# A group's heads on two halves of TensorE's rows, two f32r pieces for three bf16 pieces at 16 channels, feed-forward stages written out

### Which function is being tuned?

```python
x = x + mhsa(layernorm(x))      # 16 heads of 16 channels, causal
x = x + ffn(layernorm(x))       # silu(x W1') * (x W3'), Walsh-Hadamard transform, W2'
x = x + gqa(layernorm(x))       # 32 query heads of 8 channels over 8 key heads, causal
x = x + ffn(layernorm(x))

# each attention with heads
scores = einsum('bhqd,bhkd->bhqk', Q, K) * scale    # causal: later keys -inf
A = softmax(scores)
out = einsum('bhqk,bhkd->bhqd', A, V) @ Wo
```

### Which lines change?

In the heads stages each of the four heads of a group lies on one half of the 128 rows: heads 0 and 2 on the rows from 0, heads 1 and 3 on the rows from 64, so Q has two slots for four. At 16 channels Q and K are cut into two f32r pieces (three pairs of 16 rows and two rows for the maxima, 50 rows); at 8 channels into three bf16 pieces (six pairs of 8 rows and three, 51 rows). f32r matmuls have at least 256 columns. Chunks of the first scores go through the two heads of a pair in turn. The causal mask of a diagonal tile is added by two matmuls on the half's 64 rows instead of one on 128. The maxima go to Q by one DMA for each piece and half. The projection at 16 channels makes two pieces instead of three. The feed-forward loops are written out, with two output buffers, and the last stage stores its result chunk by chunk; the code of its removed options was not used.

```diff
-PAIRS = [(0, 0), (0, 1), (1, 0), (0, 2), (2, 0), (1, 1)]
-QUAD_LOADS = 2 * len(PAIRS) + 1
+    def rows(self, dh, half=0, maxima=0):
+        return slice(half * (P // 2), half * (P // 2) + len(self.pairs) * dh + maxima)
+    def half(self, h):
+        return h % self.halves
+    def slot(self, h):
+        return h // self.halves
...
+SPLITS = {16: Split(F32R, 2, ((0, 0), (0, 1), (1, 0)), 2), 8: Split(BF16, 3, ((0, 0), (0, 1), (1, 0), (0, 2), (2, 0), (1, 1)), 2)}
...
-                        moved(n, qf[:, n, :])
-                        moved(n, pieces[0][:, slot(n), :]).then_inc(biased, 1)
-                        if n:
-                            second(n - 1)
+                        if two:
+                            moved(n, pieces[0][:, slot(n), :]).then_inc(cast1, 1)
...
+                def low(n):
+                    dve.wait_ge(cast1, n + 1)
+                    free(dve, n)
+                    hi, lo = f(pieces[0][:, slot(n), :]), pieces[1][:, slot(n), :]
...
+                        dve.scalar_tensor_tensor(out=lo, in0=pq[:, n % 2, :], scalar=bias[:, n % nm:n % nm + 1], in1=hi,
+                                                 op0=ALU.add, op1=ALU.subtract).then_inc(cut, 1)
...
-    chunks = [(h, qt, kc) for h in range(4) for qt in range(ST) for kc in range(2)
-              if not causal or kc * CH < (qt + 1) * P]
+    chunks = [(h, qt, kc) for first_head in range(0, 4, hv) for qt in range(ST) for kc in range(2)
+              for h in reversed(range(first_head, first_head + hv)) if not causal or kc * CH < (qt + 1) * P]
...
+    least = 2 * P if split.dt == F32R else P
...
-                    for n, part in enumerate(m_parts):
-                        sp.dma_start(Q[u][mrow + n:mrow + n + 1, :, :], part[:, u, :]).then_inc(m_in, 16)
+                    for half in range(hv):
+                        mine = slice(half * 4 * ST // hv, (half + 1) * 4 * ST // hv)
+                        for n, part in enumerate(m_parts):
+                            row = split.rows(dh, half, n).stop
+                            sp.dma_start(split.words(Q[u][row:row + 1, :, :]),
+                                         split.words(part[mine, u, :])).then_inc(m_in, 16)
...
-                    pe.matmul(s1[:, bank1(q, n), 0:cols], Q[u][0:ROWS, h, qt * P:(qt + 1) * P],
-                              K[u][0:ROWS, h % kh, kc * CH:kc * CH + cols], start=True, stop=True).then_inc(s1_full, 1)
+                    cols, rows, slot = max(least, width(n)), split.rows(dh, split.half(h)), split.slot(h)
+                    pe.matmul(s1[:, bank1(q, n), 0:cols], Q[u][rows, slot, qt * P:(qt + 1) * P],
+                              K[u][rows, slot % split.keys(kh), kc * CH:kc * CH + cols],
+                              start=True, stop=True).then_inc(s1_full, 1)
...
-                        ins = pe.matmul(s2[:, bank, q0:q0 + P], ident_bf[:, :], mask_kq[:, :], start=False, stop=True)
+                        H = P // hv
+                        mine = slice(half * H, (half + 1) * H)
+                        for j in range(hv):
+                            cols = (j + 1) * H
+                            ins = pe.matmul(s2[:, bank, q0:q0 + cols], ident_bf[mine, j, :], mask_kq[mine, j, 0:cols],
+                                            start=False, stop=j == hv - 1)
...
-        py = ph.psum("py", [P, TPC, D])
+        py = [ph.psum(f"py{u}", [P, TPC, D]) for u in range(2)]
...
-                with pe.Fori(0, NCH // 2) as j:
-                    for k in range(2 * E):
-                        hidden(j, k)
-                        if k >= 2:
-                            down(j, k - 2)
-                    down(j, 2 * E - 2)
-                    down(j, 2 * E - 1)
+                for n in range(N):
+                    hidden(n)
+                    if n >= 2:
+                        down(n - 2)
+                down(N - 2)
+                down(N - 1)
...
-        store(nc, X, out)
```

More of the change, by code:

```diff
@@ L12 @@
 from contextlib import ExitStack
+from dataclasses import dataclass
 import concourse.bass as bass
@@ L33 @@
 ST = S // P
-ROWS, PIECES3 = 99, 3
 NEG = -1e30
@@ L401, in _, with order, loads, keys @@
                     highs(c)
-def set_constant_rows(pool, buffers, done):
-    for t, value in zip(buffers, (0.0, 1.0)):
-        pool.memset(t[0:ROWS + PIECES3, :, :], value).then_inc(done, 1)
-PAIRS = [(0, 0), (0, 1), (1, 0), (0, 2), (2, 0), (1, 1)]
-QUAD_LOADS = 2 * len(PAIRS) + 1
-def quad_rows(Q, K, q_scr, k_scr, i, dh):
[L417 to L423, removed]
+@dataclass(frozen=True)
+class Split:
+    dt: object
+    pieces: int
+    pairs: tuple
+    halves: int
+    def rows(self, dh, half=0, maxima=0):
[4 more added lines that the diff above has]
+        return h // self.halves
+    def order(self, h):
+        return self.half(h) * (4 // self.halves) + self.slot(h)
+    def loads(self):
+        return 2 * self.halves * len(self.pairs)
+    def keys(self, kh):
+        return max(1, kh // self.halves)
+    def words(self, ap):
+        return f(ap) if self.dt == F32R else ap
+SPLITS = {16: Split(F32R, 2, ((0, 0), (0, 1), (1, 0)), 2), 8: Split(BF16, 3, ((0, 0), (0, 1), (1, 0), (0, 2), (2, 0), (1, 1)), 2)}
+def set_constant_rows(pool, keys, split, done):
+    pool.memset(split.words(keys[:, :, :]), 1.0).then_inc(done, 1)
+def quad_rows(Q, K, q_scr, k_scr, i, dh):
+    split = SPLITS[dh]
+    hv = split.halves
+    for half in range(hv):
+        for n, (a, b) in enumerate(split.pairs):
+            rows = slice(half * (P // 2) + n * dh, half * (P // 2) + (n + 1) * dh)
+            for t, scr, part in ((Q, q_scr, a), (K, k_scr, b)):
+                mine = scr[part, i:i + 1]
+                if mine.shape[1] > 1:
+                    mine = mine.rearrange("o (s v) p n -> v p (o s) n", v=hv)[half]
+                else:
+                    mine = mine.rearrange("o h p n -> p (o h) n")
+                yield split.words(t[rows, :, :]), mine
 def qkv(nc, name, xn, weight, first, fetched, dh, q_scr, k_scr, k_rows, V, v_cols,
@@ L441, in qkv @@
     N = nm * NCH
+    split = SPLITS[dh]
+    two = split.pieces == 2
     with Phase(nc, name) as ph:
@@ L445, in qkv @@
         qf = ph.sb("qf", [P, N, CH])
-        pieces = [ph.sb(f"q{n}", [P, 2 * nm, CH], BF16) for n in range(PIECES3)]
+        pieces = [ph.sb(f"q{n}", [P, 2 * nm, CH], split.dt) for n in range(split.pieces)]
         pq = ph.psum("pq", [P, 2, CH])
@@ L491, in store @@
                             dst = k_scr[part, quads * b:quads * (b + 1), :, :, cs]
[L492 removed]
+                        sp.dma_start(dst.rearrange("g h p n -> (g h p) n"),
+                                     split.words(t[0:rows, slot(n), :])).then_inc(stored[n], 16)
                 def fetch(i):
@@ L530, in _ @@
                         if n == nm - 1:
-                            set_constant_rows(pool, first, first_set)
+                            set_constant_rows(pool, first[1], split, first_set)
                 else:
-                    set_constant_rows(pool, first, first_set)
+                    set_constant_rows(pool, first[1], split, first_set)
             @block.tensor
@@ L540, in project @@
                     if n >= 2:
-                        pe.wait_ge(biased, n - 1)
+                        pe.wait_ge(cut if two and not rms else biased, n - 1)
                     three_terms(pe, pq[:, n % 2, :],
@@ L619, in casts @@
                         act.activation(pieces[0][:, slot(n), :], qf[:, n, :], ACT.Copy).then_inc(cast1, 1)
-                        second(n)
+                        if not two:
+                            second(n)
                     for n in range(2 * nm):
@@ L633, in _ @@
                         free(act, n)
-                        moved(n, qf[:, n, :])
-                        moved(n, pieces[0][:, slot(n), :]).then_inc(biased, 1)
-                        if n:
-                            second(n - 1)
-                    second(N - 1)
+                        if two:
+                            moved(n, pieces[0][:, slot(n), :]).then_inc(cast1, 1)
+                        else:
+                            moved(n, qf[:, n, :])
+                            moved(n, pieces[0][:, slot(n), :]).then_inc(biased, 1)
+                            if n:
+                                second(n - 1)
+                    if not two:
+                        second(N - 1)
             @block.vector
@@ L679, in _ @@
                         head(n)
-                    if n and rms:
+                    if n and rms and not two:
                         third(n - 1)
+                    if two and not rms:
+                        low(n)
                     if rms and n >= (NCH - 2) * nm:
@@ L685, in _ @@
                         done = 2 * (n + 1 - (NCH - 2) * nm)
[L686 to L689, removed]
+                    if two and rms:
+                        low(n)
+                    if not two:
+                        rest(n)
```

(101 more changed lines are left out.)

206 lines of the change are left out of this document (52 added, 154 removed).

### What did one profiled run look like?

The page is one execution under the profiler, slowest core; times in us unless marked ns, Lnnn a source line. Parts: engine busy times, 40 slices in busy tenths (PEclk is TensorE's granted clock), DMA queues, the critical chain, the costliest instruction groups (busy, mean ns, idle before and its releaser), DMA issues. The chain is left out here.

```text
span 2519.6 us, 40505 instructions
## 1 busy us (share of the span) xinstructions
PE 2163.4 (86%) x13236; PEld 1255.7 (50%) x13236; DVE 1684.8 (67%) x4564; ACT 1329.8 (53%) x2768; POOL 371.4 (15%) x416
## 2 busy tenths in 40 slices
PE   3779999988983897993789997997899999999797
PEld 2422333327882776892533334786433333333686
DVE  4489999927555544655588874556788888883655
ACT  2626777775552333562536675334276676676332
POOL 2340101003323100423120003201100000000400
PEclk7758999998995998996879998998699999999899
DMA  2255534215441002552544420101211000000100
GB/s 86 67 104 157 78 56 96 48 71 202 144 138 49 1 0 103 192 152 79 128 52 53 53 28 22 32 0 33 66 19 18 17 18 17 18 15 1 51 1 33
DMA packets 114583, 157.36 MB, mean 62 GB/s; under 512 B 25672, under 2 KB 87624, under 8 KB 113000
## 3 DMA queue, kind: packets, MB, share of 16 engines
q1 hardware_dynamic: 108248, 138.18, 22.6%
q0 software_dynamic: 6144, 16.79, 2.1%
HBM read 101.86 MB, written 57.49 MB: 63 GB/s over the span
## 5 line engine op out<-in xcount | busy, mean ns | idle before, releaser
L1092 ACT ACTIVATE a_at_PR<-a_at_s 128x512 f32<-128x512 f32 (+3 forms) x896 | 439.0, 555 | 209.7 <-PE a_at_s L1004 159.1
L1117 DVE TENSOR_REDUCE a_at_mxp<-a_at_s 128x1 f32<-128x512 f32 x640 | 405.0, 683 | 42.5 <-PE a_at_s L989 40.9
L1092 ACT ACTIVATE b_at_PR<-b_at_s 128x512 f32<-128x512 f32 (+3 forms) x768 | 342.9, 490 | 145.1 <-PE b_at_s L1008 99.6
L1114 DVE CUSTOM_DVE_ANT_0 b_at_junk<-b_at_s,b_at_mask 128x128 bf16<-128x128 f32 (+3 forms) x512 | 237.9, 486 | 51.8 <-PE b_at_s L989 36.0
L1023 PE MATMUL a_at_o<-a_at_PR,a_at_VS 128*32 128x512 f32 (+3 forms) x1792 | 218.2, 559 | 0.1
L989 PE MATMUL a_at_s<-a_at_K,a_at_Q 99*128 99x512 bf16 (+1 forms) x560 | 203.8, 374 | 6.2 <-DVE a_at_mxp L1114 3.5
L1117 DVE TENSOR_REDUCE b_at_mxp<-b_at_s 128x1 f32<-128x512 f32 x256 | 175.8, 687 | 29.1 <-PE b_at_s L989 28.0
L1004 PE MATMUL a_at_s<-a_at_Q,a_at_K 99*128 99x512 bf16 (+3 forms) x560 | 189.0, 357 | 5.3 <-ACT a_at_PR L1092 5.1
L1023 PE MATMUL b_at_o<-b_at_PR,b_at_VS 128*32 128x512 f32 (+3 forms) x1536 | 163.6, 498 | 0.1
L989 PE MATMUL b_at_s<-b_at_K,b_at_Q 99*128 99x512 bf16 (+1 forms) x480 | 153.1, 339 | 9.8 <-DVE b_at_mxp L1114 6.2
L989 PE MATMUL a_at_s<-a_K,a_Q 99*128 99x512 bf16 (+1 forms) x336 | 137.1, 427 | 17.2 <-PEq L64 11.3
(11 more groups left out here) (355 smaller groups left out, 4982.9 us busy)
## 6 DMA issues: line engine op xcount, KB each, us to landing
m_xb<-xs SPq DMA_DIRECT2D x92, 128.0 KB
ys<-m_ysb SPq DMA_DIRECT2D x92, 128.0 KB, 1.7
cuts<-a_at_w_cut SPq DMA_DIRECT2D x9, 1232.0 KB, 5.4
m_whi<-cuts SPq DMA_DIRECT2D x18, 616.0 KB, 14.5
m_wlo<-cuts SPq DMA_DIRECT2D x18, 616.0 KB, 15.5
a_at_Q<-q SPq DMA_DIRECT2D x60, 128.0 KB
a_at_K<-k SPq DMA_DIRECT2D x60, 128.0 KB
q<-a_p_q SPq DMA_DIRECT2D x48, 128.0 KB, 1.8
```

Of the source, the lines that this page charges most:

```text
L1092: act.activation(PR[:, n % 4, h, q0:CH], s2[:, bank2(q, n, h), q0:CH], ACT.Exp, scale=scale).then_inc(p_ready, 1)
L1114: dve.tensor_tensor_reduce(junk[:, bank, 0:cols], s1[:, bank, 0:cols], mask[:, CH - cols:CH], 1.0, NEG, ALU.add, ALU.max, to).then_inc(s1_ ...
L1117: dve.tensor_reduce(to, s1[:, bank, 0:cols], AX.X, ALU.max).then_inc(s1_free, 1)
```

### How long did it take before?

| | before |
|---|---|
| median time | 2520.34 us |
| profiled execution: its own time, span | 2521.32 us, 2519.6 us |
| mean granted TensorE clock | 0.913 |
| PE busy | 2163.4 us (86%), 13236 matmuls |
| PE weight loads | 1255.7 us (50%) |
| DVE busy | 1684.8 us (67%) |
| ACT busy | 1329.8 us (53%) |
| POOL busy | 371.4 us (15%) |
| exponentials start and end: a0, a1, b1 | about 198 to 567, 1270 to 1536, 1819 to 2319 us |

### Faster or slower?

The kernel now needs 4.5% more time.

The changed kernel takes 2634.2 us (median of four runs, 2620.08 to 2654.6) beside 2521.56 us for the kernel before: 1.0452 times as long, 95% interval 1.0381 to 1.0523. It was forecast to be faster. The profiled execution took 2635.53 us, its span is 2633.8 us, and the mean granted clock of TensorE fell from 0.913 to 0.854.

A forecast was written before the change was run, and what follows sets the result against it. VectorE was to replace TensorE as the heads stages' bound: 117 us there, 14 from projections, 12 from feed-forward, 5 from the store, less a few us of added work, about 145 us in sum; forecast 2375 us, range 2330 to 2440.

The forecast's parts named there:

- TensorE's clock as 1.00 throughout: Three heads stages: TensorE was read as busy 97 to 100% at full clock; no fall of the clock was counted.
- The halves were to overlap as the 32-column tiles do: Heads stages: scores on alternating halves overlap like the 32-column products, eight instructions of 0.6 us in 1.06 us.
- five turns of 0.21 us: Heads stages: eight scores of a unit take some five turns for eight, a score matmul starting every 0.21 us.
- VectorE was to become the bound: Heads stages: unchanged maxima set 0.91, 0.83 and 0.82 of the lengths; at most 34, 45 and 88 us less.
- 70% of that gain kept: Heads stages: in-order waits and a three-deep ring keep some of the 167 us; 70%, 117 us, was counted.
- 2.2 had been forecast for TensorE: Heads stages: with overlapping halves, TensorE's time falls from 2.83 us a unit to about 2.2.
- up to 34 us had been hoped for: First heads stage: with VectorE as the bound, the stage becomes at most 34 us shorter.
- 369, 266 and 500 us: Three heads stages before the change: their lengths from the first exponentials to the last, as the prediction took them.
- The way to slower that was named: Heads stages: halves do not overlap, 768 added mask matmuls of about 0.06 us; about 2545 us; slower had chance 0.04.
- The projections were to give 14 us: Projections at 16 channels: a cast and a subtraction fewer per tile; some 14 us off in both.
- The feed-forward stages and the store were to give 12 and 5 us: Feed-forward: two output buffers and no loop save accumulation waits and the loop's turn, some 12 us; overlapping final store, 5 us.

### Why was the prediction wrong?

The main cause: the prediction took TensorE's clock as 1.00 throughout, and with about 50 rows in use instead of 99 the granted clock no longer holds at the higher of its two levels (2.4 GHz) in the causal stages. It averages 0.78 in the first and 0.86 in the second where it was 0.99 and 1.00, which by the two levels 1.0 and 0.5 is 44% and 28% of these stages at 1.2 GHz. They last 313 us for 244 and 554 us for 499. The run that shows it is the changed kernel with zero rows added, so that every score reads 61 to 64 rows of its half and nothing else of TensorE's work differs: the clock came back to 0.89 and 0.97, and the kernel took 2539 us for 2634, 95 of the 113 us that the change had lost.

A second pair of runs goes the same way. With the halves undone, the 8-channel stage at 51 rows took 931 us at a clock of 0.52, and with zero rows up to 99 it took 499 us at 1.00 (whole kernel 2938 and 2508 us). There the clock is not all: from a score on 51 rows to a mask on 128 it took 0.15 us at full clock, from one on 99 rows 0.06 us. Nor are the rows all that bears on the clock. With the rows of the changed kernel, the 8-channel stage rose from 0.86 to 0.96 when VectorE took its maxima over half of the columns, and to 0.98 when every second score was issued twice. What the rows and TensorE's waits each do to the clock of that stage is not parted.

The Trainium skill, "TensorE: Matmul & The Clock Gate", Part 1, says that the clock gate goes by how busy TensorE has been recently. By that rule, with the profile's busy share for busy, the stage at 51 rows, busy 930.67 of 931.30 us, should have had the full clock; the trace shows 0.52, so the profile's busy share does not tell what the clock will be.

Point by point:

- The halves were to overlap as the 32-column tiles do. They do: matmuls on two halves start 0.01 us apart. The Trainium skill, "TensorEngine Tiling (Array Packing)", Key Properties, says that different tiles can run loads and matmuls in parallel, and for the matmuls the trace agrees. The size was off at 16 channels: an f32r pair takes 0.34 us to the next pair, so eight scores some 1.4 us where five turns of 0.21 us had been counted.
- VectorE was to become the bound, its busy time setting 0.91, 0.83 and 0.82 of the stages' lengths, with 70% of that gain kept, 117 us. This step failed by itself, even where the clock held. In the middle of the non-causal stage, at full clock, VectorE rose from 91.0 to 92.6% only, and a unit of four maxima went from 2.83 to 2.70 us where 2.2 had been forecast for TensorE: VectorE worked 2.48 us and still waited 0.22 us (before: 0.34) for the first score behind the products with V. With rows filled up to 64 and the clock at 0.99 the whole stage took 356 us beside 362; up to 34 us had been hoped for. In the 8-channel stage, with rows filled up to 64 and the clock at 0.97, the stage took 504 us beside 499 before. TensorE takes its matmuls in the program's order (in the trace a second score starts 0.01 us behind a first score that had waited 0.32 us for its bank), and the first scores have three banks: with the halves it stood 52 us waiting for VectorE to free one, where it had stood 8, and the second scores stand behind them in that order. With VectorE's maxima over half of the columns this stage fell to 461 us. The Trainium skill, "TensorEngine Tiling (Array Packing)", PSUM Bottleneck, says that tiling speeds up TensorE but not the emptying of PSUM; the waits, 52 us for 8, agree.
- That TensorE's clock would stay at 1.00 was assumed without a word, and this is the step that failed most: the kernel is 4.5% slower than before, and with the rows filled up to 64 it was 0.6% slower. The kernel before read 99 rows at 8 channels too, where 51 carry data; the prediction counted what is not needed as room for a second score, and with the halves undone it was those rows that made the clock 1.00 for 0.52.
- The stages before the change lasted 362, 244 and 499 us from the first exponential to the last, not 369, 266 and 500: the second starts at 1292.5 us, not at 1270. This changes the sum little.
- The way to slower that was named, halves that do not overlap plus added mask matmuls, was put at 2545 us and was not the one. With the mask back in one matmul on 128 rows, which takes 768 matmuls away, the kernel took 2865 us, at clocks of 0.52 and 0.79 in the causal stages. With every second score issued twice in the causal stages it took 2608 us, no more than without the added work.
- The projections were to give 14 us. The first exponential of the non-causal stage comes 10 us earlier (189.2 for 199.5 us). From that stage's last to the first of the next 16-channel stage it is 735 us where it was 731: no gain of the second projection shows.
- The feed-forward stages and the store were to give 12 and 5 us. With the heads part undone and 99 rows read everywhere, the kernel took 2508.4 us beside 2522.0: 13.6 us, a little under that sum.

What stays open: the first causal stage is slower than before even with rows filled up to 64 (287 us for 244, clock 0.89). The f32r pair at 0.34 us and the matmuls of at least 256 columns may be reasons, which no run shows; two f32r pieces without halves, which would part them from the halves, were not tried.

### What carries over to other kernels?

Before rows that seem wasted are taken out of a matmul, look at the granted clock beside the busy time: a TensorE that is busy all the time can still run at half its clock (0.52 over 931 us here), and zero rows can hold it up (the same stage in 499 us). A matmul that becomes faster in an in-order stream shortens the stage only as far as the engine that frees the buffers behind it keeps up; the waits by engine, not the busy shares, show what the next bound will take. A deeper ring was not tried here. When a clock is in doubt, add work: if the time does not grow, as with the 1152 more matmuls here, the added work is not what limits the kernel, and the granted clock beside it says whether the clock does.

### What did the hardware show that was not expected?

- The granted clock went with the rows that the matmuls used: at 8 channels and without halves it was 0.52 with 48 and 51 rows and 1.00 with 96 and 99, for the same matmuls. TensorE was busy in both (100% and 97% of the stage). With halves and the rows filled from 48 and 51 to 61 and 64 it rose from 0.86 to 0.97.
- Two overlapping f32r matmuls of 512 columns take 0.34 us to the next pair, although a single 512-column bf16 matmul takes 0.21 us to the next.
- Matmuls on 128 rows between matmuls on 51 rows cost more than their own time: a 128-column mask took 0.16 us to the next score, and 0.06 us between scores on 99 rows. Two 64-row mask matmuls put back into one made the kernel 231 us slower (2864.9 for 2634.2), with the clock lower as well.
